# A four-layer network on one core: normalisations merged into the stages beside them

## What was changed

- Layer 1: normalisation, route and attention become one stage. Each tile's logits are issued two tiles behind its turn. The stores are ordered by choice, and the 16 of a choice wait for that choice's slots alone. Part of the route's scratch lies in the tile of the biases, which is loaded once the route is done with it. The attention's second product has the values as the stationary operand, padded to 32 columns and placed in four column strips, with the scores moving; the sums are copied out of PSUM, turned back and divided.
- Layer 2: the first normalisation writes the high and the low part straight from the turned tile (ScalarE and VectorE), so the split stage goes. The normalisation ahead of the second attention runs in two halves in the last unit of the linear attention. The one ahead of the experts runs in four parts at the end of the second attention.
- Layer 3: the normalisation becomes part of the route's stage.

```diff
+    def tensor(self, pe, behind=None):
+        for t in range(TILES):
+            self.tile_turn(pe, t)
+            if behind is not None and t >= 2:
+                pe.wait_ge(self.rows_taken, t - 1)
+                behind(t - 2)
+        if behind is not None:
+            for t in range(TILES - 2, TILES):
+                pe.wait_ge(self.rows_taken, t + 1)
+                behind(t)
...
+class NormaliseSplit(Normalise):
+    BEHIND, AT = 3, 8
+    def __init__(self, st, core, src, tok_out, dst, eps, w):
+        Normalise.__init__(self, st, core, src, tok_out, None, eps, also_load=w.load_first)
+        self.dst, self.w, self.hi_out = dst, w, st.sem("hi_out")
+    def vector(self, dve):
+        for part in range(self.parts):
+            self.part_stats(dve, part)
+        for t in range(TILES + self.BEHIND):
+            if t < TILES:
+                self.tile_row(dve, t)
+            if t >= self.BEHIND:
+                n = t - self.BEHIND
+                dve.wait_ge(self.hi_out, n + 1)
+                lo, hi = (col_group(x, n // 2, n % 2) for x in (self.dst.lo, self.dst.hi))
+                dve.tensor_tensor(lo, self.bank(n)[:, 0:D].rearrange("p (c q) -> p c q", c=DC), hi.bitcast(F32),
+                                  ALU.subtract).then_inc(self.rows_taken, 1)
+    def gpsimd(self, pool):
+        Normalise.gpsimd(self, pool)
+        w = self.w
+        pool.wait_ge(w.hi_ready, B)
+        pool.tensor_tensor(w.parts.lo[:, 0, :], w.raw[:, 0, :], w.parts.hi[:, 0, :].bitcast(F32), ALU.subtract
+                           ).then_inc(w.split, B)
+    def scalar(self, act):
+        w = self.w
+        for t in range(TILES):
+            if t == self.AT:
+                act.wait_ge(w.arrived[0], 96)
+                act.activation(w.parts.hi[:, 0, :], w.raw[:, 0, :], ACT.Copy).then_inc(w.hi_ready, B)
             act.wait_ge(self.rows_turned, t + 1)
-            out, turned = col_group(self.out_T, t // 2, t % 2), self.turned[:, t % self.BANKS, 0:D]
-            if not self.n_gain:
-                act.activation(out, turned.rearrange("p (c q) -> p c q", c=DC), ACT.Copy).then_inc(self.rows_taken, 1)
-                continue
-            for c in range(DC):
-                ins = act.activation(out[:, c, :], turned[:, c * P:(c + 1) * P], ACT.Identity,
-                                     bias=self.gs[:, 1, c:c + 1] if self.shift is not None else 0.0,
-                                     scale=self.gs[:, 0, c:c + 1])
-            ins.then_inc(self.rows_taken, 1)
+            act.activation(col_group(self.dst.hi, t // 2, t % 2),
+                           self.bank(t)[:, 0:D].rearrange("p (c q) -> p c q", c=DC), ACT.Copy).then_inc(self.hi_out, 1)
...
+class Attention1:
+    HD, H2, PAD = 16, 8, 32
+    def __init__(self, st, core, slots, bank4):
+        HD, H2, PAD = self.HD, self.H2, self.PAD
+        self.core, self.slots = core, slots
+        self.keys, self.e = st.sb("keys", [P, 2, DC, P]), st.sb("e", [P, 2, H2, P])
+        self.vals, self.sums = st.sb("vals", [P, 2, H2, PAD]), st.sb("sums", [P, 2, DC, P])
+        self.inv, self.part = st.sb("inv", [P, 2, H2]), st.sb("part", [P, 2, H2, HD])
+        self.ps = bank4[:].rearrange("q j (p c k) -> q j p c k", p=2, c=DC)
+        self.po = st.ps("out", [P, 2, 2, DC, P])
+        (self.ones, self.keys_ready, self.vals_ready, self.scores_ready, self.exp_ready, self.masked, self.summed,
+         self.sums_copied, self.out_ready, self.inv_ready, self.scaled, self.tile_done) = (st.sem(n) for n in (
+             "ones keys_ready vals_ready scores_ready exp_ready masked summed sums_copied out_ready inv_ready scaled "
+             "tile_done").split())
+    def own(self, t, p):
+        return t.rearrange("q (h two d) -> q h two d", two=2, d=self.HD)[:, :, p, :]
+    def sync(self, sp):
+        self.slots.load_rest(sp)
+    def gpsimd(self, pool):
+        pool.memset(self.vals[:], 1.0).then_inc(self.ones, 1)
+    def tensor(self, pe):
+        heads = [(c, j) for c in range(DC) for j in range(4)]
+        def scores(g, p, first=False):
+            pe.wait_ge(self.keys_ready, 2 * g + p + 1)
+            if not first:
+                pe.wait_ge(self.exp_ready, 2 * g + p)
+            for c, j in heads:
+                rows = self.keys[32 * j:32 * j + 32, p, c, :]
+                ins = pe.matmul(self.ps[:, j, p, c, :], rows, rows, start=True, stop=True)
+            ins.then_inc(self.scores_ready, 1)
+        def values(g, p):
+            pe.wait_ge(self.masked, 2 * g + p + 1)
+            pe.wait_ge(self.vals_ready, 2 * g + p + 1)
+            pe.wait_ge(self.sums_copied, 2 * g + p + 1)
+            for h, (c, j) in enumerate(heads):
+                ins = pe.matmul(self.po[32 * j:32 * j + 32, p, 0, c, :], self.vals[:, p, h, :], self.e[:, p, h, :],
+                                start=True, stop=True)
+            ins.then_inc(self.summed, 1)
+        def back(g, p):
+            pe.wait_ge(self.sums_copied, 2 * g + p + 3)
+            pe.wait_ge(self.tile_done, 2 * g + p + 1)
+            for c in range(DC):
+                ins = pe.transpose(self.po[:, p, 1, c, :], self.sums[:, p, c, :], self.core.ident)
+            ins.then_inc(self.out_ready, 1)
+        pe.sem_inc(self.summed, 2)
+        pe.sem_inc(self.out_ready, 2)
+        scores(0, 0, first=True)
+        scores(0, 1)
+        values(0, 0)
+        with pe.Fori(0, GROUPS - 1) as g:
+            scores(g + 1, 0)
+            values(g, 1)
+            back(g, 0)
+            scores(g + 1, 1)
+            values(g + 1, 0)
+            back(g, 1)
+        values(GROUPS - 1, 1)
+        back(GROUPS - 1, 0)
+        back(GROUPS - 1, 1)
+    def scalar(self, act):
+        core, HD = self.core, self.HD
+        def key_rows(g, p):
+            act.activation(self.keys[:, p, :, :], col_group(core.xnT, g, p), ACT.Copy,
+                           scale=core.consts[:, C_EVEN + p:C_EVEN + p + 1]).then_inc(self.keys_ready, 1)
+        def value_rows(g, p):
+            act.wait_ge(self.summed, 2 * g + p + 1)
+            act.activation(self.vals[:, p, :, 0:HD],
+                           self.own(core.xn[:, bass.ds(2 * g + p, 1), :].rearrange("q t d -> q (t d)"), p),
+                           ACT.Copy).then_inc(self.vals_ready, 1)
+        def weights(g, p):
+            act.wait_ge(self.scores_ready, 2 * g + p + 1)
+            act.activation(self.e[:, p, :, :].rearrange("q (c j) k -> q j c k", c=DC), self.ps[:, :, p, :, :], ACT.Exp,
+                           scale=HD ** -0.5).then_inc(self.exp_ready, 1)
+        def copy_sums(g, p):
+            act.wait_ge(self.summed, 2 * g + p + 3)
+            act.wait_ge(self.out_ready, 2 * g + p + 1)
+            act.activation(self.sums[:, p], self.po[:, p, 0], ACT.Copy).then_inc(self.sums_copied, 1)
+        act.sem_inc(self.sums_copied, 2)
+        key_rows(0, 0)
+        key_rows(0, 1)
+        act.wait_ge(self.ones, 1)
+        value_rows(0, 0)
+        weights(0, 0)
+        value_rows(0, 1)
+        with act.Fori(0, GROUPS - 1) as g:
+            key_rows(g + 1, 0)
+            weights(g, 1)
+            copy_sums(g, 0)
+            value_rows(g + 1, 0)
+            key_rows(g + 1, 1)
+            weights(g + 1, 0)
+            copy_sums(g, 1)
+            value_rows(g + 1, 1)
+        weights(GROUPS - 1, 1)
+        copy_sums(GROUPS - 1, 0)
+        copy_sums(GROUPS - 1, 1)
+    def vector(self, dve):
+        core, HD, H2 = self.core, self.HD, self.H2
+        def mask(g, p):
+            dve.wait_ge(self.exp_ready, 2 * g + p + 1)
+            dve.tensor_tensor(self.e[:, p, :, :], self.e[:, p, :, :], core.blk.unsqueeze(1).to_broadcast([P, H2, P]),
+                              ALU.mult).then_inc(self.masked, 1)
+        def finish(g, p):
+            n = 2 * g + p
+            dve.wait_ge(self.out_ready, n + 3)
+            o = self.po[:, p, 1].rearrange("q c (j d) -> q (c j) d", d=self.PAD)
+            dve.reciprocal(self.inv[:, p, :], o[:, :, HD]).then_inc(self.inv_ready, 1)
+            dve.wait_ge(self.inv_ready, n + 1)
+            dve.tensor_tensor(self.part[:, p, :, :], o[:, :, 0:HD],
+                              self.inv[:, p, :].unsqueeze(2).to_broadcast([P, H2, HD]), ALU.mult
+                              ).then_inc(self.scaled, 1)
+            dve.wait_ge(self.scaled, n + 1)
+            x = self.own(core.x[:, bass.ds(n, 1), :].rearrange("q t d -> q (t d)"), p)
+            dve.tensor_tensor(x, x, self.part[:, p, :, :], ALU.add).then_inc(self.tile_done, 1)
+            dve.wait_ge(self.tile_done, n + 3)
+        dve.sem_inc(self.tile_done, 2)
+        mask(0, 0)
+        with dve.Fori(0, GROUPS - 1) as g:
+            mask(g, 1)
+            finish(g, 0)
+            mask(g + 1, 0)
+            finish(g, 1)
+        mask(GROUPS - 1, 1)
+        finish(GROUPS - 1, 0)
+        finish(GROUPS - 1, 1)
...
-def split(nc, st, src, dst, w):
-    hi_ready = st.sem("hi_ready")
-    with nc.Block() as block:
-        @block.gpsimd
```

(156 more changed lines are left out.)

321 lines of the change are left out of this document (123 added, 198 removed).

## What the kernel has to compute

```python
# layer 1: 16 heads of 16; within segments of 64 tokens, each head attends over every second token
scores = einsum('bnhqd,bnhkd->bnhqk', g, g) * 16 ** -0.5
out = einsum('bnhqk,bnhkd->bnhqd', softmax(scores), g)
# layer 1 experts: top 4 of 32 by logits = xn @ gate_w.T + gate_b, softmax over the four,
# y = sum of weight * expert(xn)

# layer 2: attention(xn) is a gated linear attention (16 heads); its ffn is a block of its own:
h = xn + attention2(rmsnorm(xn, ln1_w))
ffn = h + moe(rmsnorm(h, ln2_w))

# layer 3: attention(xn) normalises xn once more (gamma, beta); top 2 of 8 experts by logits = xn @ gate_w
x_norm = (xn - mean) / sqrt(var + 1e-5) * gamma + beta
```

## Baseline

| what | us |
|---|---|
| median of 3 runs | 2282.66 (2282.42 to 2283.59) |
| profiled execution: time / span | 2282.95 / 2281.2 |
| TensorE busy in the span | 1945.4 (85%) |
| VectorE / ScalarE / GpSimd busy | 1389.3 / 719.2 / 617.4 |
| layer 1: turns of the normalised tiles, TensorE | 169.8 to 175.7 |
| layer 1: logits, TensorE | 176.5 to 187.1 |
| layer 1: slots of one choice, VectorE (product, sum) | 0.69 + 0.69 |
| layer 1: attention, first to last matmul | 227.3 to 303.6 |
| layer 1: scores / values of one tile, TensorE | 1.24 / 3.60 |
| layer 2: first normalisation's rows, VectorE | 551.0 to 556.2 |
| layer 2: its first projection, TensorE | 570.0 |
| layer 2: last addition of the second attention, VectorE | 1682.5 to 1683.7 |
| layer 3: issue of its weights, SyncE | 1877.1 to 1904.9 |
| layer 3: issue to landing of its gain / shift | 8.7 / 7.6 |
| layer 3: turns of its own normalisation, TensorE | 1919.0 to 1929.0 |

### One profiled run, no edit

The page is one execution under the profiler, slowest core; times in us unless marked ns, Lnnn a source line. Parts: engine busy times, 40 slices in busy tenths (PEclk is TensorE's granted clock), DMA queues, the critical chain, the costliest instruction groups (busy, mean ns, idle before and its releaser), DMA issues. The chain is left out here.

```text
span 2281.2 us, 35255 instructions
## 1 busy us (share of the span) xinstructions
PE 1945.4 (85%) x13136; PEld 1547.6 (68%) x13136; DVE 1389.3 (61%) x2954; ACT 719.2 (32%) x1266; POOL 617.4 (27%) x574
## 2 busy tenths in 40 slices
PE   5753969971999999999999995989968985989995
PEld 2242957751899999999999984455557874756663
DVE  4576445548777777777777774666544775433334
ACT  2221324432333333333333322145532223222221
POOL 0132835551122222212222122622322101521111
PEclk9875569995999999999999997999988995999998
DMA  8317424425000000000000001000001006111114
GB/s 306 124 31 216 159 98 150 150 100 182 1 1 22 1 22 22 1 22 1 22 1 22 2 1 30 1 1 2 2 18 32 8 19 222 57 50 45 46 46 132
DMA packets 101584, 134.97 MB, mean 59 GB/s; under 512 B 11536, under 2 KB 75948, under 8 KB 100912
## 3 DMA queue, kind: packets, MB, share of 16 engines
q1 hardware_dynamic: 90288, 102.16, 14.2%
q0 software_dynamic: 11136, 30.62, 3.7%
HBM read 81.94 MB, written 50.81 MB: 58 GB/s over the span
## 5 line engine op out<-in xcount | busy, mean ns | idle before, releaser
L972 POOL TENSOR_TENSOR a_rstd<-a_ms,consts 128x8 f32<-128x8 f32 x32 | 52.3, 1635 | 384.3 <-DVE a_ms L1317 384.3
L110 PE MATMUL a_ring<-a_w_hi,l_xnT_hi 128*128 128x256 f32 x512 | 155.0, 303 | 0.0
L110 PE MATMUL a_ring<-a_w_hi,l_xnT_lo 128*128 128x256 f32 x512 | 144.6, 282 | 0.0
L110 PE MATMUL a_ring<-a_w_lo,l_xnT_hi 128*128 128x256 f32 x512 | 144.4, 282 | 0.0
L2289 POOL DMA_INDIRECT l_slots_in<-xn,f_row_of x96 | 107.6, 1121 | 86.3 <-DVE f_row_of L2494 35.0
L2698 POOL DMA_INDIRECT l_pairs_out<-f_yb,f_to_row x96 | 95.9, 999 | 98.0 <-ACT f_yb L2673 70.5
L1085 PE MATMUL a_pab<-a_w_o,a_oT 128*128 128x256 f32 x512 | 118.9, 386 | 2.4 <-ACT a_oT L1214 2.4
L267 PE MATMUL n_turned<-consts,xn 128*128 128x128 f32 x128 | 24.4, 372 | 105.9 <-DVE xn L251 105.9
L1272 DVE RECIPROCAL a_rT<-a_rT 128x256 f32<-128x256 f32 x64 | 111.4, 1743 | 0.0
L1085 PEld LDWEIGHTS a_pab<-a_w_o,a_oT 128*128 128x128 f32 x512 | 99.9, 200 | 13.0 <-ACT a_oT L1214 3.2
L1316 DVE TENSOR_REDUCE a_ms<-a_on 128x8 f32<-128x1024 f32 x32 | 39.1, 1220 | 111.7 <-ACT a_on L1235 111.7
(11 more groups left out here) (453 smaller groups left out, 5386.3 us busy)
## 6 DMA issues: line engine op xcount, KB each, us to landing
l_slots_in<-l_zeros SPq DMA_DIRECT2D x4, 3120.0 KB, 23.4
f_xb<-l_slots_in SPq DMA_DIRECT2D x12, 1040.0 KB, 5.8
f_gate_up_w<-l_pairs_out SPq DMA_DIRECT2D x16, 512.0 KB, 8.7
l_slots_in<-l_zeros SPq DMA_DIRECT2D x4, 1300.0 KB, 17.4
f_xb<-l_slots_in SPq DMA_DIRECT2D x40, 130.0 KB, 2.1
f_down_w<-L_ffn_w_down_dram SPq DMA_DIRECT2D x1, 4096.0 KB
f_gate_w<-L_ffn_w_dram SPq DMA_DIRECT2D x2, 2048.0 KB, 10.3
f_up_w<-L_ffn_w_dram SPq DMA_DIRECT2D x2, 2048.0 KB, 18.8
```

Of the source, the lines that this page charges most:

```text
L110: ins = pe.matmul(out, a, b, start=start and k == 0, stop=stop and k == 2, **kw)
L972: pool.tensor_tensor(rstd[:], ms[:], core.consts[:, C_HALF:C_HALF + 8], ALU.pow).then_inc(s["rstd_ready"], 1)
```

## A guess before measuring

The prediction put the change at the hand-overs between stages, with each layer's long middle unchanged. Gains of 8 + 4 + 13 + 6 + 6 = 37 us gave 2246 us, range 2234 to 2262.

## On the chip

The edit saved 1.7% of the run time.

The changed kernel takes 2244.31 us (median of 4 runs, 2241.36 to 2245.70); the kernel before took 2282.54 us beside it (4 runs). The ratio is 0.983 with a 95% interval of 0.9815 to 0.9846, so it is faster by 38.2 us. The forecast was 2246 us, 2234 to 2262.

The account below looks back on a forecast made before the run.

Parts of the forecast that it names:

- Between the attentions: Layer 2, last projection to second attention: of a 19.6 us gap, four microseconds of turns and a border remain; 13 us gained.
- Ahead of layer 2's experts: Layer 2, last addition to logits: 23.9 us shrink to about 17.5, three quarters of statistics done beside; 6 us gained.
- Layer 1: 8 us expected: Attention stage, ended by GpSimd's 64 stores: earlier stores, a pause and a border gone; faster second product off the path.
- an earlier start of three times 1.45 us: Layer 1: the first 16 stores may start after one choice's slots in place of four; part of the 8 us.
- interleaving them with the turns: Layer 1's logits: brings little, since TensorE needs 5.9 and 10.6 us for the two either way.
- Layer 2's first normalisation: Split ran 12.5 us behind the last row; VectorE alternating rows and subtractions should end some 4 us earlier.
- Layer 3: 6 us expected: VectorE's 15.0 us wait at a border goes, but gain and shift land near 1915; only about 6 us come back.
- The strongest way to slower: Layer 1's new attention chain fails to overlap: a tile takes 8 us, not 4.69; time near 2296; slower 0.04.

## Afterwards

### Why the prediction was right, and where its terms were not

**The main cause.** The kernel became 38.2 us faster (2282.54 to 2244.31 us, ratio 0.983, interval 0.9815 to 0.9846) because waits at five hand-overs between stages shrank, while the long middles kept their length (the experts of layer 1 took 228.2 and 228.0 us, those of layer 2 169.6 and 169.6). In the profiled executions the hand-overs gave 11.4 (layer 1), 3.3, 14.3 and 6.0 (layer 2) and 3.9 us (layer 3), and the rest of layer 3 another 2.5. The largest part was put back by itself: with only the normalisation between layer 2's attentions in a stage of its own again, the kernel took 2258.74 us, 14.4 more, and 12.7 more in that piece of the profile. The forecast of 2246 us was right in its way of reckoning, hand-over by hand-over. That it came within 2 us is partly luck: two of its errors, of +3.4 and −2.1 us, partly cancelled, and the pieces sum to 41.6 us, 4.6 more than forecast, while the medians differ by only 38.2.

**Between the attentions: 13 us expected, 14.3 found.** The prediction took a gap of 19.6 us between the two attentions on TensorE and left some turns and a border in it. After the change the gap is 4.8 us: TensorE turns the first eight tiles while it would have waited, and only the other eight stand behind the last projection.

**Ahead of layer 2's experts: 6 us expected, 6.0 found in the profile.** From the last addition to the logits 16.4 us pass in place of 23.9, where 17.5 were expected. The statistics of the last quarter and its rows stay behind that addition, as foreseen. So this end became 7.5 us shorter, and the attention ahead of it 1.4 us longer (264.2 us before, 265.7 after, from its first product to the last addition): the 6.0 hit the forecast partly by chance.

**Layer 1: 8 us expected, 11.4 found. This is the step that failed.** The prediction said that the attention's faster second product is off the path, since GpSimd's 64 stores end the stage and go at their own pace. They do end it, but their pace is not their own. A store takes 0.96 us, and if it begins while VectorE multiplies by the mask (1.22 us), it is held until that ends: in the kernel before one took 1.81 us and ended 0.83 us behind the mask. Stores and tiles fall into step at three stores to a tile. Three stores alone need 3.79 us, so a tile of 4.69 us holds them for 0.90 and one of 4.27 us for 0.48 on average, as measured (0.90 before, 0.34 and 0.61 in turn after). So the shorter tile of the new attention (4.27 us for 4.69) cut the holds beside the attention from 13.4 to 6.5 us, and with 0.5 us in the route the stores became 7.4 us quicker. Three runs show it:

- With the old loop put back into the merged stage, slow stores of 1.86 us returned, and the holds beside the attention were 13.5 us again. The stores took 93.4 us from first to last start in place of 87.4.
- With the stores in the old order they started 5.4 us later but took 88.8 us from first to last start. So the order accounts for at most 1.3 us of the pace.
- With the mask cut to one column of each head, 60 of the 64 stores took 0.96 us and no other more than 1.17, the holds beside the attention were 0.3 us, and the 64 took 80.1 us. (One run.)

The whole of the 11.4 us: 2.2 from the earlier first store (choice by choice), 2.5 from the pause at the border, 7.4 from the pace, less 0.7 because 5.6 us and not 4.9 pass between the last store and the experts' first product. Without the pace this comes to 4.0 us, so the term of 8 was also too high in what it did count. The part named there, an earlier start of three times 1.45 us, was about halved (2.2 us), because the logits ended at 189.0 us and not at 187.1: interleaving them with the turns cost 1.8 us instead of bringing a little.

The Trainium skill, page "SBUF — State Buffer", section "Who interferes with whom", says that a VectorE instruction with two SBUF inputs contends with a GpSimd instruction that reads SBUF, and that the order of issue decides which of the two blocks. The trace agrees for a store that begins inside a mask (1.81 us in place of 0.96). The same section infers that such a product does not stall the transfers that GpSimd issues; here the measurement decides, and it does hold these stores.

**Layer 2's first normalisation: 4 us expected, 3.3 found.** The mechanism was right: the 12.5 us of splitting behind the last row became alternating rows of 0.40 and subtractions of 0.41 us. One row took 3.60 us and ended 0.15 us behind a subtraction of the weights on GpSimd (3.97 us), and TensorE stood idle for 3.71 us behind it. That this subtraction is the cause is read from the times; it wasn't tried separately. The same section of the Trainium skill's page "SBUF — State Buffer" has `tensor_scalar`, the operation of this row, among those that can contend with GpSimd, and says that whoever issues first blocks the other for the whole instruction; the row of 3.60 us would fit that.

**Layer 3: 6 us expected, 3.9 found.** The mechanism was right and the size off. The prediction said that VectorE's wait of 15.0 us for the issue of the weights would go, and that most of it would come back as a wait for the attention's gain and shift, issued behind those weights. ScalarE then waited 11.74 us for them. The landing was forecast well: the copies started 38.6 us behind the layer's first statistics, which is 1915.8 on the time axis of the kernel before, and the prediction had 1915. But there they had started at 1919.7 anyway, so that this landing left 4 to 5 us to gain and not 6; that last step was mis-sized. With the two issued first and nothing else changed, the kernel took 2237.06 us, and the stretch up to layer 3's attention 44.5 us in place of 55.0. So the change left 10.5 us of that stretch unused, behind two transfers whose place in the queue was not changed.

**The strongest way to slower** was that the new attention's longer chain would not overlap and a tile would take 8 us. It took 4.27.

**What is open.** Piece by piece the profiles show 41.6 us, the medians 38.2. The profile after is that of the quickest run. The second attention of layer 2, up to the logits and with the same code, took 282.1 us there and in one other kernel, and 285 to 286 in the four other kernels run; its granted clock over the first 110 us was 0.94 or 0.95 in the two, and 0.89 in each of the four. The kernel before had 0.94 there in its profile, so the 6.0 us ahead of layer 2's experts compare like with like; against the other four kernels' 285 to 286 the 288.1 of before would show only 2 to 3. The runs without a profile don't tell which of the two they had, so how much of this gain is in the medians stays open. Other stretches of unchanged code scatter too, by 1 to 2 us. That is why the totals of the runs with the old loop (2254.84 us) and the old order (2255.16 us) contain several us that aren't theirs: of 9.6 and 15.6 us of longer span, 5.0 and 5.6 lie ahead of layer 1's experts. The 2.5 us in the rest of layer 3 weren't followed up, beyond one observation: eight matmuls took 3.00 us before and 1.89 after, with a granted clock of 0.71 and 0.86 over the attention's first 10 us.

### What to carry to other kernels

Cost a hand-over from the gap on the engine that bounds the kernel, and ask for each piece moved into the stage before it which small transfer it will now wait for: two loads of 256 numbers each, issued behind 12 MB of weights, kept 10.5 us here. An engine that "goes at its own pace" should be checked row by row: if the duration of one operation has two values (0.96 and 1.86 us) that alternate with another engine's loop, it may go at that loop's pace, and then a faster loop or a shorter operation in it can be worth time. Statistics and rows that fit into idle time of the stage before need no stage.

### What the runs showed of the hardware

- In all seven traces an indirect store from GpSimd was held by a VectorE product or sum of two SBUF operands only where it began inside it, and then it ended some 0.83 us (0.82 to 0.88) behind that operation's end, where its own 0.96 us did not end later. (The first store of each kernel takes about 0.2 us more than this, for a reason that no row shows.) It works for short operations too: with the short mask the store of 255.14 us began inside an addition to x of 0.29 us that ended at 255.31, and took 1.01 us. A store that began first held nothing up and was not held: the store of 238.39 us had begun 0.46 us before the mask of 238.85, and neither was slower (0.96 and 1.22 us); the same goes for a store of 218.37 and a product of 218.52.

- TensorE's granted clock fell within the same stretch of the same code at different points. The changed kernel and the one with the gain first, by stretches of 5 us (length, busy us and count of TensorE, weight loads, VectorE, ScalarE, GpSimd, then granted clock, DMA share, GB/s):

```profile
1445.00:1450.00 5.00, 4.64 (x48) 3.56 (x50) 4.96 (x8) 0.31 (x1) 3.89 (x4) 1.00 0.01 3
1450.00:1455.00 5.00, 3.09 (x22) 1.90 (x22) 4.39 (x8) 0.00 (x0) 0.73 (x1) 0.77 0.00 0
1455.00:1460.00 5.00, 5.00 (x30) 3.52 (x34) 2.12 (x4) 0.00 (x0) 0.00 (x0) 0.50 0.00 0
```

```profile
1445.00:1450.00 5.00, 4.46 (x38) 2.87 (x34) 4.64 (x8) 1.02 (x1) 3.43 (x4) 0.94 0.02 3
1450.00:1455.00 5.00, 5.00 (x30) 3.69 (x29) 4.28 (x7) 0.00 (x0) 2.66 (x2) 0.50 0.00 0
```

In the 10 us before 1445 TensorE had been busy for 4.39 us or more of each 5 in both, at the upper level (2.4 GHz, granted 1.00), before it fell to the lower one (1.2 GHz, granted 0.50). In the second kernel it fell earlier, within 1445 to 1450 us, although that kernel was 1.9 us behind in the program there (its first 5 us of this attention were granted 0.66, those of the first kernel 1.00); 28 matmuls that took 2.56 us in the first took 4.64 in the second. No run tells why.
